# Edge types stored as bf16 and compared on VectorE, coefficient parts summed in one operation, three half turns of one-hots, bank numbers in packed words, and bank waits relayed by GpSimd

## The diff under test

Types are loaded in the setup, cast to bf16 on VectorE, stored to DRAM and reloaded, one kilobyte a row, into the buffer in which VectorE then compares them in place; even and odd partitions now hold the two halves. The three parts of a coefficient lie side by side in PSUM and one reduction sums them. One-hots have three half turns instead of two. A turn's bank numbers are packed in one word, two bits each, from which TensorE takes one by a mask. GpSimd waits on `slots_free` with counts from a table and signals `slots_ok`, on which TensorE waits.

```diff
 COEF_MM = 6
+COEF_TYPES, COEF_SUM, COEF_OUT = 4, 7, 9
 CHALF = CCH * P // 2
-CBUF = 3
 PARTS = 3
-AHEAD = 5
+HALVES = 3
+HU = U // 2
+BANK_BITS = 2
...
+        types_dram = nc.dram_tensor("types_dram", (TC * P * P,), BF16, kind="Internal").ap()
...
-        wc_parts = sb("wc_parts", [P, PARTS, 2, BASES], BF16)
+        wc_parts = sb("wc_parts", [P, 2, BASES, PARTS], BF16)
...
+        rings = u0[:, :, :].rearrange("p g k -> p (g k)")
+        half = HU * (P + LO)
+        halves = [ohbuf[:, 0:half], ohbuf[:, half:2 * half], rings[:, 0:half]]
+        ohA = [h[:, 0:HU * P].rearrange("p (u k) -> p u k", u=HU) for h in halves]
+        ohB = [h[:, HU * P:].rearrange("p (u k) -> p u k", u=HU) for h in halves]
         u1 = ohbuf[:, 0:NG * PART].rearrange("p (g k) -> p g k", g=NG)
...
             load_rows(norm_f, norm, ld_norm)
+            load_rows(type_i, etype, ld_type)
...
-                sp.dma_start(wc_sb[h * TYPES:(h + 1) * TYPES, h, :], w_comp).then_inc(ld_par, 16)
+                sp.dma_start(wc_sb[h:P:2, h, :], w_comp).then_inc(ld_par, 16)
+            sp.wait_ge(types_cut, 1)
+            sp.dma_start(tiles_view(types_dram, 0, TC), type_b).then_inc(types_st, 16)
...
-                pool.memset(weights[:, 0, u:u + 1], float(1 << BASE + U - 1 - u) if u else 0.0).then_inc(pool_c, 1)
+                pool.memset(weights[:, 0, u:u + 1], float(1 << BANK_BITS * u)).then_inc(pool_c, 1)
                 pool.memset(weights[:, 1, u:u + 1], float(1 << BASE + u - 1) if u else 0.0).then_inc(pool_c, 1)
-            pool.wait_ge(dve_c, 2)
-            def load_types(turn, typed_before=None):
-                b = turn % CBUF if isinstance(turn, int) else typed_before[1]
-                lo = turn * (CCH * P)
-                span = slice(lo, lo + CCH * P) if isinstance(turn, int) else ds(lo, CCH * P)
-                if typed_before is not None:
-                    pool.wait_ge(typed, typed_before[0])
-                pool.dma_start(etypes[:, b, :], etype[span].rearrange("(h e) -> h e", h=2).unsqueeze(1)
-                               .broadcast_to([2, TYPES, CHALF])).then_inc(et_in[b], 16)
-            def type_rows(b, loaded, copied=None):
-                pool.wait_ge(et_in[b], loaded)
-                pool.sem_inc(passed, 1)
-                if copied is not None:
-                    pool.wait_ge(coef_cp, copied)
-                    pool.sem_inc(passed, 1)
-                pool.tensor_scalar(cbuf[:, b, :], etypes[:, b, :], typ[:, 0:1], None, ALU.is_equal).then_inc(typed, 1)
-            def store_coefs(turn, half):
-                pool.wait_ge(coef_cp, turn + 1)
-                at = turn * (CCH * BASES)
-                span = slice(at, at + CCH * BASES) if isinstance(turn, int) else ds(at, CCH * BASES)
-                pool.dma_start(coef_dram[:, span], coef_out[:, half]).then_inc(coef_st[half], 16)
...
+            def load_types(c, b):
+                lo = c * (CCH * P)
+                span = slice(lo, lo + CCH * P) if isinstance(c, int) else ds(lo, CCH * P)
+                pool.dma_start(cbuf[:, b, :], types_dram[span].rearrange("(h e) -> h e", h=2).unsqueeze(0)
+                               .broadcast_to([TYPES, 2, CHALF])).then_inc(et_in[b], 16)
+            def reload_types(c, b):
+                pool.wait_ge(coef_mm, c - (HALVES - 1))
+                load_types(c, b)
+            def store_coefs(c, b):
+                pool.wait_ge(coef_cp, c + 1)
+                at = c * (CCH * BASES)
+                span = slice(at, at + CCH * BASES) if isinstance(c, int) else ds(at, CCH * BASES)
+                pool.dma_start(coef_dram[:, span], coef_out[:, b]).then_inc(coef_st[b], 16)
+            free_regs = [pool.alloc_register(f"free{i}") for i in range(HU)]
+            def pass_free(c):
+                first = c * HU
+                pool.load(free_regs, tab_free[0:1, slice(first, first + HU) if isinstance(c, int) else ds(first, HU)])
+                for reg in free_regs:
+                    pool.wait_ge(slots_free, pool.snap(reg, min_val=1, max_val=NW + RING - 1))
+                    pool.sem_inc(slots_ok, 1)
+            pool.wait_ge(types_st, 16)
+            for c in range(HALVES):
+                load_types(c, c)
+            pool.wait_ge(tables_in, 4)
+            pass_free(0)
+            pass_free(1)
+            reload_types(HALVES, 0)
+            assert (CT_TURNS - 1 - HALVES) % HALVES == 0
             pool.addr_align(BLOCK, offset=0, max_nops=0)
+            with pool.Fori(0, (CT_TURNS - 1 - HALVES) // HALVES) as q:
+                for j in range(HALVES):
+                    pass_free(q * HALVES + (j + 2))
+                    reload_types(q * HALVES + (j + 1 + HALVES), (j + 1) % HALVES)
+                    store_coefs(q * HALVES + j, j)
+            for c in range(CT_TURNS - HALVES, CT_TURNS + 1):
+                pass_free(c + 1)
+                store_coefs(c - 1, (c - 1) % HALVES)
+            with pool.Fori(CT_TURNS + 2, TURNS) as c:
+                pass_free(c)
...
             step(dve.tensor_copy(src_f[:], src_i[:]), False)
+            dve.wait_ge(ld_type, 16 * 3)
+            dve.tensor_copy(type_b[:], type_i[:]).then_inc(types_cut, 1)
...
+            step(dve.tensor_single_scalar(bank_s[0:1, :], ws_s[0:1, :], RING - 1, ALU.bitwise_and))
+            for k, row in enumerate((bank_s, moves)):
+                step(dve.tensor_tensor(turn(moved[:, k]), turn(row), weights[:, k].unsqueeze(1).broadcast_to([1, TURNS, U]),
                                        ALU.mult), k == 1)
             step(dve.tensor_reduce(bits[0:1], moved[0:1].rearrange("p k (c u) -> p k c u", u=U), AX.X, ALU.add))
-            step(dve.scalar_tensor_tensor(tab_count[:], turn_at(ws_s, 0), float(RING), bits[0:1, 0], ALU.add, ALU.add), False)
+            step(dve.tensor_copy(tab_bank[:], bits[0:1, 0]), False)
+            step(dve.tensor_single_scalar(tab_free[:], ws_s[0:1, :].rearrange("p (n k) -> p n k", k=2)[:, :, 1], float(RING),
+                                          ALU.add), False)
...
-            def part_of_coefs(k):
-                return ps[:, 4, k * CCH * BASES:(k + 1) * CCH * BASES]
-            def first_parts(c):
+            def type_rows(c, b, loaded):
+                dve.wait_ge(et_in[b], loaded)
+                dve.tensor_scalar(cbuf[:, b, :], cbuf[:, b, :], typ[:, 0:1], None, ALU.is_equal).then_inc(typed, 1)
+            def sum_parts(c):
                 dve.wait_ge(coef_mm, c + 1)
-                dve.tensor_copy(coef_sum[:], part_of_coefs(0)).then_inc(coef_read, 1)
-            def next_part(c, k):
-                dve.wait_ge(coef_read, c * PARTS + k)
-                dve.tensor_tensor(coef_sum[:], part_of_coefs(k), coef_sum[:], ALU.add).then_inc(coef_read, 1)
-            def finish_coefs(c, half, stored):
-                dve.wait_ge(coef_read, c * PARTS + PARTS)
+                if not (isinstance(c, int) and c == 0):
+                    dve.wait_ge(coef_cp, c)
+                dve.tensor_reduce(coef_sum[:], ps[:, 4, 0:CCH * BASES * PARTS].rearrange("p (n k) -> p n k", k=PARTS),
+                                  AX.X, ALU.add).then_inc(coef_read, 1)
+            def finish_coefs(c, b, stored):
+                dve.wait_ge(coef_read, c + 1)
                 if stored is not None:
-                    dve.wait_ge(coef_st[half], stored)
+                    dve.wait_ge(coef_st[b], stored)
                 tiles = slice(c * CCH, (c + 1) * CCH) if isinstance(c, int) else ds(c * CCH, CCH)
-                dve.tensor_tensor(coef_out[:, half].rearrange("p (t b) -> p t b", b=BASES),
-                                  coef_sum[:].rearrange("p (t b) -> p t b", b=BASES),
-                                  norm_col[:, tiles].unsqueeze(2).broadcast_to([P, CCH, BASES]),
-                                  ALU.mult).then_inc(coef_cp, 1)
-            def onehots(c, half=None, stored=None):
-                first = isinstance(c, int) and c == 0
+                dve.tensor_tensor(coef_out[:, b].rearrange("p (h i b) -> p i h b", h=2, b=BASES),
+                                  coef_sum[:].rearrange("p (i h b) -> p i h b", h=2, b=BASES),
+                                  norm_col[:, tiles].rearrange("p (h i) -> p i h", h=2).unsqueeze(3)
+                                  .broadcast_to([P, CCH // 2, 2, BASES]), ALU.mult).then_inc(coef_cp, 1)
+            def onehots(c, phase, loaded=None, stored=None, coefs=True):
                 for u in range(U):
-                    if not first and u % 5 == 0:
-                        dve.wait_ge(pairs_done, c * U + (u + 5 - U))
+                    h = (2 * phase + u // HU) % HALVES
                     s = c * U + u
                     col = slice(s, s + 1) if isinstance(s, int) else ds(s, 1)
-                    if u % 5 == 0:
-                        cols = slice(s, s + 5) if isinstance(s, int) else ds(s, 5)
-                        dve.tensor_tensor(ohA[:, u:u + 5, :], iota16[:, 0:P].unsqueeze(1).broadcast_to([P, 5, P]),
```

(155 more changed lines are left out.)

29 lines of the change are left out of this document (16 added, 13 removed).

## What the kernel has to compute

```python
def _L0_gnn_ref(x, edge_index, W_in, b_in, W_out, b_out):
    h = x @ W_in + b_in
    deg = jax.ops.segment_sum(jnp.ones(row.shape[0]), row, num_segments=N)
    edge_weight = deg_inv_sqrt[row] * deg_inv_sqrt[col]
    for _ in range(3):
        cur = jax.ops.segment_sum(cur[col] * edge_weight[:, None], row, num_segments=N)
        acc = acc + cur
    return (acc / 4) @ W_out + b_out

def _L1_gnn_ref(x, weight, w_comp, h_bias, loop_weight, norm, src, dst, etypes):
    W_rel = jnp.einsum('rb,bio->rio', w_comp, weight)
    h_all = jnp.einsum('ni,rio->nro', x, W_rel)
    msg = h_all[src, etypes] * norm
    agg = jax.ops.segment_sum(msg, dst, num_segments=x.shape[0])
    return jax.nn.relu(agg + h_bias + x @ loop_weight)

edge_index = jnp.stack([src, dst])          # dst is sorted, and denser at low nodes
h = jnp.maximum(_layernorm(x), 0.0)
x = x + _L0_gnn_ref(h, edge_index, ...)
h = jnp.maximum(_layernorm(x), 0.0)
x = x + _L1_gnn_ref(h, ..., edge_weight1, src, dst, edge_type_64)
```

## Where the time went without the edit

| | us |
|---|---|
| median of 3 runs (1128.1 to 1135.03) | 1128.37 |
| the profiled execution's own time | 1126.62 |
| its span | 1125.0 |
| TensorE busy in matmuls | 890.1 |
| VectorE busy | 812.3 |
| GpSimd busy | 555.3 |
| ScalarE busy | 358.3 |

### Profiler output for the unedited kernel

The page is one execution under the profiler, slowest core; times in us unless marked ns, Lnnn a source line. Parts: engine busy times, 40 slices in busy tenths (PEclk is TensorE's granted clock), DMA queues, the critical chain, the costliest instruction groups (busy, mean ns, idle before and its releaser), DMA issues.

```text
span 1125.0 us, 27667 instructions
## 1 busy us (share of the span) xinstructions
PE 890.1 (79%) x5568; PEld 596.5 (53%) x5569; DVE 812.3 (72%) x2477; ACT 358.3 (32%) x706; POOL 555.3 (49%) x581
## 2 busy tenths in 40 slices
PE   4777777777677769999982888988888888887666
PEld 3622222222223349999971666766665666565434
DVE  7799999999975545544451768777777878888544
ACT  0402344555565530000131445353443332221000
POOL 4055555555420000000015777777777777777773
PEclk9565555555555559999995999999999999999878
DMA  5013444565532220001139211111111111111113
GB/s 134 5 54 86 99 107 118 123 130 129 120 88 78 70 53 1 2 2 29 37 96 318 60 49 50 48 49 49 50 51 49 51 49 52 51 51 52 49 52 86
DMA packets 86977, 79.46 MB, mean 71 GB/s; under 512 B 33772, under 2 KB 73757, under 8 KB 86797
## 3 DMA queue, kind: packets, MB, share of 16 engines
q0 software_dynamic: 39504, 41.84, 14.7%
q1 hardware_dynamic: 47420, 36.97, 12.4%
HBM read 50.02 MB, written 8.09 MB: 52 GB/s over the span
## 4 chain that ended last, share of the span: by engine, by line
PE 30%; DVE 22%; issue 14%; DMA 14%; DVEq 8%; POOL 7%; ACT 2%; SPq 1%; POOLq 0%; ACTq 0%
PE ps L1036 13%; DVE ohbuf L746 9%; PE ps L1104 8%; DMA CT<-h_dram,src_col 8%; POOL CT L569 7%; PE ps L962 5%; DVE CT L859 4%; DMA CT<-stage 4%; DVEq L862 2%; DVE CT L862 2%; DVE ohbuf L743 2%; PE ps L1084 2%; DVEq L112 2%; DVEq L859 1%; DMA CT<-x 1%
## 5 line engine op out<-in xcount | busy, mean ns | idle before, releaser
L569 POOL DMA_INDIRECT CT<-h_dram,src_col x391 | 392.7, 1004 | 127.0 <-issue 97.5
L1104 PE MATMUL ps<-CT 128*128 128x256 f32 x1180 | 312.8, 414 | 77.6 <-DVE CT L862 39.3
L962 PE MATMUL ps<-ohbuf 128*128 128x400 bf16 x590 | 246.1, 510 | 89.8 <-DVE ohbuf L746 56.0
L1104 PEld LDWEIGHTS ps<-CT 128*128 128x128 f32 x1180 | 207.5, 196 | 177.5 <-issue 159.4
L862 DVE SCALAR_TENSOR_TENSOR CT<-iota,dlP,CT 128x256 f32<-128x256 int16 x590 | 286.4, 485 | 5.8
L859 DVE COPY CT<-CT 128x128 f32 x590 | 138.2, 234 | 140.2 <-PE ps L1104 68.0
L746 DVE TENSOR_SCALAR ohbuf<-iota,keys 128x400 bf16<-128x400 int16 x590 | 205.1, 386 | 0.0
L962 PEld LDWEIGHTS ps<-ohbuf 128*128 128x128 bf16 x590 | 63.0, 107 | 253.4 <-issue 226.2
L1243 ACT COPY CT<-ps 128x256 f32<-128x256 f32 x200 | 77.6, 388 | 330.9 <-PE ps L1104 327.2
L1184 ACT CAST stage<-ps 128x800 bf16<-128x800 f32 x100 | 82.5, 825 | 188.1 <-PE ps L962 169.8
L743 DVE TENSOR_TENSOR ohbuf<-iota,keys 128x640 bf16<-128x640 int16 x118 | 96.2, 815 | 38.4 <-PE ps L962 38.1
(11 more groups left out here) (164 smaller groups left out, 529.1 us busy)
## 6 DMA issues: line engine op xcount, KB each, us to landing
CT<-stage SPq DMA_DIRECT2D x200, 100.0 KB, 3.4
u<-edge_type POOLq DMA_DIRECT2D x48, 256.0 KB, 10.5
CT<-h_dram,src_col POOLq DMA_INDIRECT x391, 2.6
coef_dram<-coef_out POOLq DMA_DIRECT2D x49, 64.0 KB, 7.9
CT<-coef_dram SPq DMA_DIRECT2D x1, 3048.0 KB, 11.1
out<-CT SPq DMA_DIRECT2D x4, 256.0 KB
ohbuf<-x SPq DMA_DIRECT2D x3, 320.0 KB, 4.2
x_dram<-ohbuf SPq DMA_DIRECT2D x3, 320.0 KB, 2.4
```

The lines of the kernel that those rows point to most:

```text
L569: pool.indirect_dma_start(out=gring[:, (j + 1) % GRING, :], out_offset=None, in_=h2_dram, in_offset=bass.IndirectOffsetOnAxis(ap=src_col[: ...
L962: pe.matmul(ps[:, ds(counted.place(counts[u][0], RING), 1), 0:LO], ohA[:, u, :], ohB[:, u, :], start=False, stop=True, skip_group_check=Tr ...
L1104: pe.matmul(ps[:, ds(summed.place(counts[u][0], RING), 1), 0:WIN * BASES], gpair[:, u, :], kpair[:, u, :, :].rearrange("p b d -> p (b d)") ...
```

## A guess before measuring

The prediction took VectorE to bound the counting of edges, with TensorE able to follow. From 1128 us it took 25 for shorter turns and 10 more, and added 5 for the setup: 1098 us, range 1072 to 1124.

## Measured

The kernel now needs 2.9% less time.

| | before | after |
|---|---|---|
| median, us (4 runs each) | 1129.92 | 1097.38 |
| lowest to highest, us | 1128.1 to 1135.03 | 1097.19 to 1100.07 |
| profiled execution's own time, us | 1126.62 | 1097.19 |
| its span, us | 1125.0 | 1095.7 |
| mean granted TensorE clock | 0.812 | 0.852 |

The kernel became faster: the ratio of the times is 0.971, with a 95% interval of 0.9673 to 0.9748.

What follows compares the result with a forecast made beforehand.

Steps and rivals of the forecast that it cites:

- VectorE sets the pace: While edges are counted, VectorE is busy 27.96 of 28.00 us and sets the turn at about 5.5 us.
- GpSimd's comparison slows VectorE's: GpSimd's comparison of types, 1.60 us a turn, stretches VectorE's; without it the ten `ohB` comparisons fall to 2.5 us a turn.
- A turn falls from 5.5 to 5.0 us, 25 us over 49 turns: VectorE's turn: comparisons 4.0 us in all, four coefficient operations (some 0.9 us) lost, three operations gained; 25 us less.
- The single prices: VectorE's three added operations a turn: types about 0.27 us, a reduction of 384 values about 0.45 us, the product 0.25 us.
- TensorE's shorter register work lets it follow: TensorE must follow VectorE; its 509 ns matmul is near the new pace, but fewer register operations should shorten its slots.
- Ten us more, mostly in the last ten turns: Fewer TensorE register operations and the third half turn of one-hots give 10 us, mostly where VectorE waits for TensorE.
- Five us for the setup: In the setup VectorE waits earlier, for types queued behind x, with table work still ahead of it: plus 5 us.
- The smaller type transfers are off the path: The smaller transfers of types were taken to be off the path; no term in the sum.
- The way to slower: 509 ns a slot and a hop of the relay: TensorE keeps 509 ns a slot, turns 5.5 us; setup costs 8 us, GpSimd's relay adds a late hop: 1145 us.

## Looking back

### Why the prediction was right, and where its steps missed

The forecast was 1098 us, from 1072 to 1124; measured were 1097.38 us. That it is so close is luck: the forecast had VectorE alone as the limit, and three of its terms missed and made up for each other (turns 4 to 47 gained 22.7 us, where 25 were forecast for 49 turns; the start and the last ten turns 8.2, where 10 were; the setup cost 1.2 us instead of 5). The main cause of the gain is that a turn of the first 48 had two bounds of nearly the same height, and the change lowered both: VectorE, slowed by GpSimd's comparison of types, and TensorE's own instruction stream. With the comparison alone put back on GpSimd the changed kernel takes 1116.88 us; with TensorE's old counting alone put back, 1116.18 us; with both back, 1114.72 us, no more than with one. Each holds the turns 16 to 31 at 5.46 to 5.51 us, where the changed kernel has 4.85. With one of the two put back, some 12 of the 31 us are left (beside these runs the kernel before took 1127.75 to 1128.70 us).

**VectorE sets the pace.** Half of the truth. The forecast read it from VectorE's 27.96 us busy of 28.00. But TensorE, which shows as busy in matmuls for only 21.02 us of the same 28, was nearly as full: a turn's own instructions, with nothing to wait for, took it 5.3 us, and 5.7 us in the one turn of three with the loop's branch, 5.43 us on average. That is read where only TensorE's old counting was put back and VectorE had time to spare. The 509 ns that the forecast took for a slot are the length of one matmul, and matmuls overlap: from start to start a slot cost 0.48 us, and register instructions, which don't count as busy, spaced the slots.

**GpSimd's comparison slows VectorE's.** Right, and shown by a run: with GpSimd comparing, the mean `ohB` comparison is 399 ns, without it 317. The Trainium skill, "SBUF — State Buffer", section "Who interferes with whom", says that a VectorE instruction in a mode with two ports contends with GpSimd, as does one with two SBUF inputs beside a GpSimd instruction that reads SBUF; whichever issues first holds the ports for its whole instruction, and the other blocks. The trace agrees that the two engines collide, but not on the amount. In the kernel before:

```profile
221.54 2.16 DVE L746 TENSOR_SCALAR ohbuf<-iota,keys 128x400 bf16<-128x400 int16 x5
222.01 1.58 POOL L508 TENSOR_SCALAR u<-u,typ 128x512 bf16<-128x512 int32 x1
```

Beside GpSimd's comparison of 1.58 us the five `ohB` comparisons took 2.16 us instead of 1.25, a loss of 0.9 us. Two of the five were stretched, to 0.82 and 0.72 us; the one between them took its usual 0.31 us while GpSimd's instruction ran on.

**A turn falls from 5.5 to 5.0 us, 25 us over 49 turns.** Nearly the right size: over turns 4 to 47 it fell by 22.7 us in 44 turns, 0.52 us each. That hides two errors that cancel. A turn with nothing in VectorE's way was shorter than forecast, 4.74 us, as five comparisons in a row cost 1.16 us from start to start and not 1.25; the turns from 16 to 31 gained 0.71 us each, those from 32 to 47 only 0.30 us. There VectorE no longer sets the pace (its windows show 40.35 us busy of 51.00 from 247 to 298 us), and TensorE waits for cleared banks, which GpSimd passed on late: over turns 33 to 47 by some 15 us at least. With TensorE's old counting, in which it waits for the banks itself without GpSimd's relay, turns 32 to 47 take 5.59 us, although the slots are slower. The single prices were close: types 0.27 us (0.27 from start to start), reduction 0.45 us (0.47), product 0.25 us (0.21).

**TensorE's shorter register work lets it follow.** Right in direction, and undersized in weight: it stood in the forecast as a condition. It was half of the cause: it brought a slot from 0.48 to 0.33 us, and without it the turn stays at 5.45 us.

**Ten us more, mostly in the last ten turns.** The step that missed. The last ten turns and a half gained 2.8 us, and 2.6 us of that were lost again between VectorE's last half turn and TensorE's last slot. The gain came at the other end: turns 0 to 3 gained 8.0 us (23.1 instead of 31.1). With two half turns again they take 25.6 us, with TensorE's old counting 26.1, with the comparison on GpSimd 24.1, so all three have a share in it. With two half turns the whole kernel took 1101.83 us, so the third is worth 4.4 us, little more than the spread of the runs (1099.23 to 1101.99 against 1097.19 to 1100.07).

**Five us for the setup.** Oversized: +1.2 us at the first turn. VectorE waits 2.71 us for the types, but no longer for x. GpSimd's three early loads of types, 256 KB each, are gone (the first 28 us moved 108 instead of 135 GB/s), and x came in time; that the one made room for the other is likely, and no run shows it.

**The smaller type transfers are off the path.** Doubtful, to judge by the late turns. ScalarE's waits from 229 to 298 us in both traces (us in total, times, longest), before:

```profile
ACT stage L1184 <- PE ps L962: 16.2, 18, 1.3
ACT stage L1184 <- DMA CT<-stage: 12.2, 6, 2.3
```

and after:

```profile
ACT stage L1218 <- PE ps L989: 25.3, 20, 2.5
ACT stage L1218 <- issue: 0.6, 1, 0.6
```

The 12.2 us of waits for the transfers from `stage` are gone. GpSimd's queue moves 16432 packets instead of 39504. With the comparison on GpSimd and TensorE's old counting both put back, turns 32 to 47 take 5.46 us against 6.16 before, 11 us over 16 turns, which is most of the 13 us that this run keeps. The run shows the gain; that the lighter transfers cause it is argued from the waits, and no run changed them alone. The third half turn, which that run keeps, is a weak rival: taking it from the changed kernel left these turns at 5.85 us against 5.87.

**The way to slower: 509 ns a slot and a hop of the relay.** The 509 ns are no price of a slot (their median stayed at 513 ns); from start to start it fell from 0.48 to 0.33 us. The relay does come late in places: at 261.93 us TensorE starts some 1.6 us after ScalarE had cleared the banks, with a transfer's issue and a register load in GpSimd's queue ahead of the signal. But moving that load within the turn changed nothing (1097.28 and 1098.07 us), as GpSimd's queue keeps its length of some 2.9 us a turn between two signals; what the relay costs in all stays open. Leaving it out while keeping the bank words cost 40 us: TensorE then loads five counts a turn itself, 1.3 us each time, and the kernel took 1137.58 us.

### What to carry to other kernels

An engine that is never idle need not be the only bound: beside it, add up what the next engine does in a row, from start to start, register instructions and register loads included, since those don't show as busy and their time can be put down to a wait for another engine. Where two bounds are level, undo each alone and both together; if the three agree, it is the slower of two that counts, and neither half pays by itself. Compare the stage's own turns (here 5.46 to 5.51 us), as whole times can agree by chance. Work that hinders an engine from beside it (here 1.6 us of GpSimd a turn) can cost that engine more than doing the work itself (0.27 us).

### What the runs showed of the hardware

- A register load costs by the register: one count took TensorE 303 ns (median of 59), five took 1317 ns, and 1257 ns on GpSimd, so some 250 ns for each further one. The Trainium skill, "Runtime: NRT & Kernel Launch", section "Instruction fetch mechanics", puts a `TENSOR_LOAD` at about 200 ns a register; here the table lies in SBUF, and the trace shows some 250 ns.
- TensorE's granted clock rose though it was busy for less of the time: from 84 to 112 us it was 0.56 with 21.59 us busy before, and 0.87 with 19.17 us busy after. From 94 to 96 us it was at 1.00, its level of 2.4 GHz, and four slots from 94.82 us took 1.22 us. The two of a pair start 0.22 us apart there, but the second pair starts 0.66 us after the first, so 0.33 us a slot, as at 0.50. The turns of this stretch gained nothing from a doubled clock: TensorE has 0.7 us of idle time, put down to VectorE, before these four slots and again behind them, and VectorE is busy 27.97 of the 28 us.
